# Cross attention and a top-2 expert layer: w1 split once into a DRAM scratch, and w2's halves side by side

## What was changed

w1 is no longer held in SBUF. It is read in eight pieces of 128x1024 during the attention of batches 0 to 2 (three, three, two). ScalarE copies a piece to its high part, GpSimd subtracts for the low part, and SyncE's queue stores both to a DRAM scratch. Later both halves of the expert's w1, 2 MB, are loaded for every tile into one of two buffers. w2's high and low parts stand next to each other, so that high x high and high x low of the second layer are one matmul of 512 columns: the first goes to the left half of a PSUM bank, the second to the right half. VectorE adds the right half first and then the left half.

```diff
+W1_PIECES = ((0, 1, 2), (3, 4, 5), (6, 7))
...
-        w1raw = place("w1raw", [P, E, DC, H])
-        w2hi = place("w2hi", [P, E, HC, D], F32R)
-        w2lo = place("w2lo", [P, E, HC, D], F32R)
+        w1split = nc.dram_tensor("w1_split", (E, P, 2, DC, H), F32)
+        w1stage = place("w1_stage", [P, 2, H])
+        w1halves = place("w1_halves", [P, 2, 2, H], F32R)
+        w2s = place("w2_split", [P, E, HC, 2, D], F32R)
...
-        w1hi = place("w1hi", [P, 2, DC, H], F32R)
-        w1lo = place("w1lo", [P, 2, DC, H], F32R)
+        w1t = place("w1_tile", [P, 2, 2, DC, H], F32R)
...
 # SyncE
+            def store_w1(k):
+                e, c = k // DC, k % DC
+                sp.wait_ge(s_w1lo, k + 1)
+                sp.dma_start(w1split[e, :, :, c, :], w1halves[:, k % 2, :, :].bitcast(F32)).then_inc(s_w1out[k % 2], 16)
+
+            def load_w1(t, r, first=False):
+                e = sp.value_load(table[0:1, 0, bass.ds(t, 1)], min_val=0, max_val=E - 1)
+                if not first:
+                    sp.wait_ge(s_h, HC * (t - 1))
+                sp.dma_start(w1t[:, r, :, :, :].rearrange("p k c h -> p (k c h)").bitcast(F32),
+                             w1split[bass.ds(e, 1), :, :, :, :].rearrange("a p k c h -> p (a k c h)")).then_inc(s_w1t[r], 16)
+
...
+                for k in W1_PIECES[b]:
+                    store_w1(k)
                 x1_out(b)
...
+            for r in range(2):
+                sp.wait_ge(s_w1out[r], 16 * E * DC // 2)
             sp.wait_ge(s_table, 1)
+            sp.wait_ge(s_kq, 4 * B)
+            sp.wait_ge(s_prod, 2 * B)
+            load_w1(0, 0, True)
+            sp.wait_ge(s_cross, 2 * B)
+            load_w1(1, 1, True)
...
+            def tile(t, r, turn):
+                if not (isinstance(t, int) and t == NT - 1):
+                    load_tile(t + 1, 1 - r, turn + r)
+                load_w1(t, r)
...
 # GpSimd
-            def split_w1(t, r, first=False):
...
-                e = pool.value_load(table[0:1, 0, bass.ds(t, 1)], min_val=0, max_val=E - 1)
-                pool.wait_ge(s_w1hi, 2 * t + 2)
...
-                for c in range(DC):
-                    nc.gpsimd.tensor_tensor(w1lo[:, r, c, :], w1raw[:, bass.ds(e, 1), c, :].rearrange("p a h -> p (a h)"),
-                                            w1hi[:, r, c, :].bitcast(F32), ALU.subtract).then_inc(s_w1lo, 1)
+            def split_w1(k):
+                pool.wait_ge(s_w1hi, k + 1)
+                nc.gpsimd.tensor_tensor(w1halves[:, k % 2, 1, :], w1stage[:, k % 2, :],
+                                        w1halves[:, k % 2, 0, :].bitcast(F32), ALU.subtract).then_inc(s_w1lo, 1)
...
-                    load_w1(b + 2)
+                if b < B - 1:
+                    for k in W1_PIECES[b]:
+                        split_w1(k)
                 if b == B - 1:
-                    split_w1(0, 0, True)
                     scatter(b - 1, (0,))
                 rsqrt(b, mv2, vare2, rstd2, nmr2, s_mv2, s_rstd2, s_xhat)
...
             def tile(t, r, turn):
-                split_w1(t + 1, 1 - r)
-                add_rows(t - 1, 1 - r)
...
+                add_rows(t, r)
...
 # ScalarE
+            def split_w1(k):
+                if k + 1 < E * DC:
+                    if k:
+                        act.wait_ge(s_w1lo, k)
+                    load_w1(k + 1)
+                act.wait_ge(s_w1in[k % 2], 16 * (k // 2 + 1))
+                if k >= 2:
+                    act.wait_ge(s_w1out[k % 2], 16 * (k // 2))
+                nc_act(w1halves[:, k % 2, 0, :], w1stage[:, k % 2, :], ACT.Copy).then_inc(s_w1hi, 1)
...
                 split_w2(4 * b + 2)
+                if b < B - 1:
+                    for k in W1_PIECES[b]:
+                        split_w1(k)
                 if b:
                     exp_gap(b - 1)
...
 # VectorE
-                    v.tensor_tensor(yk[:, s, :], ps[:, y_bank(t, s), 0:D], kb[:, bass.ds(e, 1), :].rearrange("p a d -> p (a d)"),
-                                    ALU.add).then_inc(s_yk, 1)
+                    v.tensor_tensor(yk[:, s, :], ps[:, y_bank(t, s), D:2 * D], kb[:, bass.ds(e, 1), :].rearrange("p a d -> p (a d)"),
+                                    ALU.add).then_inc(s_yp, 1)
+                for s in slots(t):
+                    dve.wait_ge(s_yp, chunks(t) + s + 1)
+                    v.tensor_tensor(yk[:, s, :], ps[:, y_bank(t, s), 0:D], yk[:, s, :], ALU.add).then_inc(s_yk, 1)
...
 # TensorE
-                pe.wait_ge(s_w1lo, 2 * t + 2)
+                pe.wait_ge(s_w1t[r], 16 * (turn + 1))
...
-                        mm(dst, hh, whi, start=(h == 0), stop=False)
-                        mm(dst, hh, wlo, start=False, stop=False)
-                        last = mm(dst, hl, whi, start=False, stop=(h == HC - 1))
+                        mm(ps[:, y_bank(t, s), :], hh, w2s[:, bass.ds(e, 1), h, :, :].rearrange("p a k d -> p (a k d)"),
+                           start=(h == 0), stop=False)
+                        last = mm(ps[:, y_bank(t, s), 0:D], hl, w2s[:, bass.ds(e, 1), h, 0, :].rearrange("p a d -> p (a d)"),
+                                  start=False, stop=(h == HC - 1))
```

More of the change, by code:

```diff
@@ L214, in log_bank @@
             return LOGL if b == B - 1 else LOG
-        s_cst, s_wqk, s_wvo, s_wr, s_b1, s_b2, s_w1 = [sem(n) for n in
-            ("rest_of_constants_in", "wq_wk_in", "wv_wo_in", "wr_br_in", "b1_in", "b2_in", "w1_in")]
+        s_cst, s_wqk, s_wvo, s_wr, s_b1, s_b2 = [sem(n) for n in
+            ("rest_of_constants_in", "wq_wk_in", "wv_wo_in", "wr_br_in", "b1_in", "b2_in")]
+        s_w1in = [sem(f"w1_stage_in{i}") for i in range(2)]
+        s_w1out = [sem(f"w1_halves_written{i}") for i in range(2)]
+        s_w1t = [sem(f"w1_tile_in{i}") for i in range(2)]
+        s_yp = sem("y_low_part_shifted")
         s_fwd = sem("forward_transform_in")
@@ L346, in _ @@
             load_tile(2, 0, 1)
+            load_w1(2, 0)
             load_tile(3, 1, 1)
+            load_w1(3, 1)
             load_tile(4, 0, 2)
+            load_w1(4, 0)
             sp.wait_ge(s_table, 2)
@@ L355, in _ @@
                 sp.wait_ge(s_scat[r], 16 * 2 * NI * (B // 2))
-            in_pairs(sp, load_tile, EARLY, ND - 1)
-            for t in range(ND, NT):
-                load_tile(t, t % 2, t // 2)
+            def tile(t, r, turn):
+                if not (isinstance(t, int) and t == NT - 1):
+                    load_tile(t + 1, 1 - r, turn + r)
+                load_w1(t, r)
+            load_tile(EARLY, EARLY % 2, EARLY // 2)
+            in_pairs(sp, tile, EARLY, ND - 2)
+            for t in range(ND - 1, NT):
+                tile(t, t % 2, t // 2)
         @block.gpsimd
@@ L368, in step @@
                 pool.wait_ge(s_pool, n[0])
-            def load_w1(e):
-                pool.dma_start(w1raw[:, e, :, :], w1[e].rearrange("(c p) h -> p c h", p=P)).then_inc(s_w1, 16)
             def rsqrt(b, src, v, r, m, ready, done, read):
@@ L417, in scatter @@
                             oob_is_err=True).then_inc(s_scat[r], 16)
-            def split_w1(t, r, first=False):
-                if first and t == 0:
-                    pool.wait_ge(s_table, 1)
-                e = pool.value_load(table[0:1, 0, bass.ds(t, 1)], min_val=0, max_val=E - 1)
-                pool.wait_ge(s_w1hi, 2 * t + 2)
-                if not first:
-                    pool.wait_ge(s_h, HC * (t - 1))
-                for c in range(DC):
-                    nc.gpsimd.tensor_tensor(w1lo[:, r, c, :], w1raw[:, bass.ds(e, 1), c, :].rearrange("p a h -> p (a h)"),
-                                            w1hi[:, r, c, :].bitcast(F32), ALU.subtract).then_inc(s_w1lo, 1)
+            def split_w1(k):
+                pool.wait_ge(s_w1hi, k + 1)
+                nc.gpsimd.tensor_tensor(w1halves[:, k % 2, 1, :], w1stage[:, k % 2, :],
+                                        w1halves[:, k % 2, 0, :].bitcast(F32), ALU.subtract).then_inc(s_w1lo, 1)
             step(nc.gpsimd.memset(mhalf[:, :, :], -0.5))
@@ L432, in _ @@
             rsqrt(0, mv, vare, rstd, nmr, s_mv, s_rstd, s_xn)
-            load_w1(0)
             rsqrt(1, mv, vare, rstd, nmr, s_mv, s_rstd, s_xn)
             fold_ctx(1)
-            load_w1(1)
             step(nc.gpsimd.memset(blank[:, :, :], 0.0))
@@ L479, in tile @@
             def tile(t, r, turn):
-                split_w1(t + 1, 1 - r)
-                add_rows(t - 1, 1 - r)
-            split_w1(1, 1, True)
+                add_rows(t, r)
             scatter(B - 2, (1,))
-            split_w1(2, 0)
-            split_w1(3, 1)
             scatter(B - 1)
@@ L492, in _ @@
             add_rows(0, 0, True)
-            split_w1(4, 0)
             pool.wait_ge(s_scat[1], 16 * 2 * NI * (B // 2))
[L495 to L502, removed]
+            in_pairs(pool, tile, 1, ND - 1)
+            for t in range(ND, NT):
                 add_rows(t, t % 2)
@@ L541, in split_w2, with load_w1 @@
                 e, h = k // 4, 2 * (k % 4)
```

(63 more changed lines are left out.)

## The computation

```python
x = x + xattn(layernorm(x), ctx, ctx, wq, wk, wv, wo)
# expert layer of width H = 1024, E = 4 experts, top K = 2
xf = layernorm(x).reshape(-1, 256)
topk_vals, topk_idx = top_k(xf @ wr + br, 2)
gates = softmax(topk_vals)
h = gelu(einsum('nd,edh->enh', xf, w1) + b1[:, None, :])
y = einsum('enh,ehd->end', h, w2) + b2[:, None, :]
c = einsum('eh,ehd->ed', gelu(b1), w2) + b2
out = einsum('nk,nkd->nd', gates, y_sel - c_sel + c.sum(axis=0))
x = x + out
```

## The kernel as it stood

| | |
|---|---|
| median time | 404.68 us |
| profiled execution: span | 401.4 us |
| PE / PEld busy | 353.8 / 327.6 us |
| VectorE / GpSimd / ScalarE busy | 334.4 / 258.3 / 176.4 us |
| PE busy, 0 to 50, 50 to 100, 100 to 150 us | 45.9, 49.6, 46.3 us |
| PE busy, 150 to 200 us | 36.4 us, granted clock 0.86 and 0.80 |
| PE busy, each 25 us from 200 to 350 us | 23.4 to 24.5 us |
| PE busy, 350 to 402 us | 33.0 us, granted clock 0.93 and 0.73 |
| cast of hidden to its high part, 200 to 350 us | 48 of 128x512, mean 1855 ns |
| GpSimd's w1 subtraction, 200 to 350 us | 24 of 128x1024, mean 2961 ns |
| y additions of VectorE, 200 to 350 us | 128x256, mean 420 ns |
| DMA moved | 34.70 MB, mean 86 GB/s; most in a slice 385 GB/s |

### Its profile

The page is one execution under the profiler, slowest core; times in us unless marked ns, Lnnn a source line. Parts: engine busy times, 40 slices in busy tenths (PEclk is TensorE's granted clock), DMA queues, the critical chain, the costliest instruction groups (busy, mean ns, idle before and its releaser), DMA issues.

```text
span 401.4 us, 8211 instructions
## 1 busy us (share of the span) xinstructions
PE 353.8 (88%) x2463; PEld 327.6 (82%) x2464; DVE 334.4 (83%) x693; ACT 176.4 (44%) x362; POOL 258.3 (64%) x255
## 2 busy tenths in 40 slices
PE   7899999999897995991999999999999999997950
PEld 7788688687694995991999989989899899986950
DVE  4548688697999999889789899999998999999750
ACT  1434565564255773523256444544445344540220
POOL 3460614648276888584586777867787678878541
PEclk9999999999999998797799999999999999998966
DMA  8960435346245420223533213321222112210200
GB/s 278 385 217 30 131 133 187 109 174 191 78 135 153 165 82 2 82 69 94 107 53 55 40 13 53 53 40 36 27 48 47 32 15 37 42 17 12 28 11 0
DMA packets 25820, 34.70 MB, mean 86 GB/s; under 512 B 2976, under 2 KB 22336, under 8 KB 25792
## 3 DMA queue, kind: packets, MB, share of 16 engines
q0 software_dynamic: 7664, 12.67, 15.2%
q1 hardware_dynamic: 13776, 17.48, 13.4%
q10 hardware_dynamic: 4352, 4.20, 3.6%
HBM read 22.17 MB, written 12.56 MB: 87 GB/s over the span
## 4 chain that ended last, share of the span: by engine, by line
PE 27%; POOL 23%; DVE 22%; issue 15%; DMA 7%; POOLq 2%; ACT 1%; SPq 1%; DVEq 0%; ACTq 0%
POOL w1lo L427 9%; PE banks L1181 7%; POOL out L474 5%; DVE hidden_lo L998 5%; POOL y_gated L465 4%; DVE hidden_hi L996 3%; PE banks L1156 3%; PE banks L1204 3%; DMA out<-y_gated,tokens_tile 2%; POOL rows_by_expert L414 2%; DVE row_shift L1053 2%; DVE table_f L899 1%; PE banks L1369 1%; PE banks L1370 1%; PE banks L1371 1%
## 5 line engine op out<-in xcount | busy, mean ns | idle before, releaser
L996 DVE CAST hidden_hi<-hidden 128x512 fp32r<-128x512 f32 (+1 forms) x76 | 101.8, 1340 | 1.6 <-ACT hidden L636 1.5
L427 POOL TENSOR_TENSOR w1lo<-w1raw,w1hi 128x1024 fp32r<-128x1024 f32 x38 | 99.2, 2872 | 3.2 <-ACT w1hi L614 2.8
L1369 PE MATMUL banks<-w2hi,hidden_hi 128*128 x280 | 81.4, 291 | 12.6 <-DVE y_shifted L1007 9.6
L1370 PE MATMUL banks<-w2lo,hidden_hi 128*128 x280 | 81.4, 291 | 0.0
L1371 PE MATMUL banks<-w2hi,hidden_lo 128*128 x280 | 81.2, 290 | 0.0
L1353 PE MATMUL banks<-xhat_hi,w1hi 128*128 128x256 f32 x256 | 74.5, 291 | 7.4 <-POOL w1lo L427 6.2
L636 ACT ACTIVATE hidden<-banks,b_tile 128x256 f32<-128x256 f32 x128 | 53.5, 472 | 55.6 <-PE banks L1355 45.1
L1354 PE MATMUL banks<-xhat_lo,w1hi 128*128 128x256 f32 x256 | 73.0, 285 | 0.0
L1355 PE MATMUL banks<-xhat_hi,w1lo 128*128 128x256 f32 x256 | 72.9, 285 | 0.0
L474 POOL DMA_INDIRECT out<-y_gated,tokens_tile x35 | 56.7, 1620 | 15.3 <-issue 15.3
L1369 PEld LDWEIGHTS banks<-w2hi,hidden_hi 128*128 128x128 f32 x280 | 55.5, 198 | 13.2 <-issue 13.2
(11 more groups left out here) (216 smaller groups left out, 671.1 us busy)
## 6 DMA issues: line engine op xcount, KB each, us to landing
rows_in<-rows_by_expert SPq DMA_DIRECT2D x16, 261.0 KB, 2.8
w1raw<-in_L_ffn_w POOLq DMA_DIRECT2D x4, 1024.0 KB, 6.3
w_stage<-in_L_ffn_w ACTq DMA_DIRECT2D x16, 256.0 KB, 3.2
x_ring<-in_x SPq DMA_DIRECT2D x4, 512.0 KB, 5.6
ctx_ring<-in_ctx SPq DMA_DIRECT2D x4, 512.0 KB, 4.6
residual_ring<-in_x SPq DMA_DIRECT2D x4, 512.0 KB, 8.1
out<-residual_ring SPq DMA_DIRECT2D x4, 512.0 KB, 2.6
rows_by_expert<-blank_row SPq DMA_DIRECT2D x6, 261.0 KB, 3.1
```

What stands on the lines that cost most here:

```text
L427: nc.gpsimd.tensor_tensor(w1lo[:, r, c, :], w1raw[:, bass.ds(e, 1), c, :].rearrange("p a h -> p (a h)"), w1hi[:, r, c, :].bitcast(F32), AL ...
L996: v.tensor_copy(hhi[:, r, two, 0:n], hs[:, two, 0:n]).then_inc(s_hhi, 1)
L1369: mm(dst, hh, whi, start=(h == 0), stop=False)
L1370: mm(dst, hh, wlo, start=False, stop=False)
```

## Measured

The edit cost 4.4% of the run time.

The changed kernel takes 423.19 us (median of 4 runs) against 404.78 us: 1.0443 times as long, 95% interval 1.0369 to 1.0516. It is slower, and outside the predicted range. Its profiled execution has a span of 420.1 us; TensorE is busy 353.7 us (353.8 before), VectorE 261.3 us (334.4), GpSimd 186.2 us (258.3), ScalarE 148.0 us (176.4). So TensorE has as much to do as before and waits 19 us longer for it, though every other engine has less.

What follows compares the result with a forecast made beforehand. With the subtractions out, TensorE was to bound the tile loop: 404.7 + 16 (front) - 15 (loop) - 13 (stretch from 125 to 200 us) - 6 (tail) = 387 us. Predicted: 388 us, range 375 to 402.

Steps and rivals of the forecast that it cites:

- The expected gain of the tile loop: Tile loop from tile 4 on: with the w1 subtractions out, 14 to 15 us less over 12 tiles.
- what held the loop before: Tile loop from tile 4: GpSimd's w1 subtractions, 5.32 us a tile, stall VectorE's casts; these two engines, not TensorE, set the limit.
- the stretch behind the first stage: From 125 to 200 us, where TensorE idled 14 of 50 us: 13 us less.
- the tail: End of the kernel, with its half tiles: 6 us less.
- batches 0 and 1 lose about 7 us each and batch 2 some 2 to 4: First stage: ScalarE's eight new copies stand ahead of copies that others need; 16 us more in all.
- a rate of 4 us a piece: First stage: each new ScalarE copy waits for GpSimd's subtraction of the piece before, about 4 us a piece.
- the tile loads have a tile's time to land and cost nothing: Tile loop: loads of 2 MB a tile each have over a tile's time to land; no cost in the sum.
- 180 GB/s: Tile loop: rate of the loads, 2 MB in 11.7 us, below the 385 GB/s that the first slices reached.
- 11.7 us against 12.97, over 12 tiles 14 to 15 us less: Tile loop: TensorE's 12.0 us of matmuls and transposes, less 0.3 us by the 512-column matmul, bounds a tile.
- its strongest way to the other side: Loads delay row loads and scattered additions 1.5 us a tile, front loses 22 us: about 411 us; chance of slower 0.11.
- the 512-column matmul: Second layer in the tile loop: estimated at 0.22 us, saving 0.3 us a tile.
- the second y addition, which the prediction took as covered: Tile loop: VectorE gains four additions of about 0.4 us in place of two, and stays below 10 us.

## Afterwards

### Why the prediction was wrong

**The main cause of the slowdown** is the split of w1 placed in the first stage, on ScalarE and GpSimd. The projection of the last batch starts 25.5 us later (84.5 to 110.0 us). With the scratch filled by DRAM copies of as many bytes, and the split left out on both engines, it started at 84.2 us, and the kernel took 0.9793 times the kernel before instead of 1.0443, about 26 us less. The expected gain of the tile loop, which could have paid for some of it, largely did not come: VectorE took 13.02 us a tile against 12.99, and TensorE went from tile 5 to tile 15 in 124.6 us against 127.7, 3.1 us less where 1.27 us a tile, about 13 us, were forecast.

**Right: what held the loop before.** The prediction said that GpSimd's w1 subtractions make VectorE's casts stand still, and that the two engines thus bound the loop. With the subtractions out, the mean cast of 128x512 fell from 1864 to 511 ns between 225 and 340 us, and no cast stood for 5 us. The section "SBUF: two separate sides" of the page SBUF — State Buffer of the Trainium skill says that GpSimd and some VectorE operations lock a shared port pair for a whole instruction. The traces agree: in the kernel before, a cast began at 270.17 us, 0.07 us behind a pair of subtractions of 5.32 us, and took 5.54 us.

**Right: the stretch behind the first stage, and the tail.** Forecast were 13 and 6 us less. By TensorE's transposes of a tile's rows, with which its work on a tile begins, the stretch from tile 0 to tile 5 became 12.4 us shorter, and that from tile 15 to the end 5.5 us.

**Wrong: "batches 0 and 1 lose about 7 us each and batch 2 some 2 to 4".** The step was a rate of 4 us a piece, from the subtraction alone. It left out that the third piece of a batch needs the slot of the first, whose store must land. ScalarE was held 12.7 us in batch 0: 3.4 us for the subtraction, 6.1 us for the store, the rest its own three copies. The two batches lost 25.5 us, not 14: TensorE waited 11.8 and 9.2 us for ScalarE's copies of the transform, and then ran the same matmuls 3.0 and 1.5 us slower. TensorE's granted clock fell from 1.00 to 0.50 in the first idle stretch, and the prediction had no term for that. With a third slot the last batch's projection started 5.8 us earlier, so the store is under a quarter of the loss; with the 4.5 us of the clock it leaves about 15 us for pieces that stand one after another in front of ScalarE's copies for the next transform (the two shares may overlap). Batch 2 and the routing added 6.6 us (the last early scatter was issued 32.1 us late).

**Wrong: the tile loads have a tile's time to land and cost nothing.** The sum compared 180 GB/s with the highest rate seen, and asked only whether the load itself is in time. It is. But the loads share the DMA engines with small transfers that others wait for. The two loads for tiles 0 and 1, 4 MB, were issued as the scatters landed: the last scatter took 7.98 us in place of 3.71, and the row load behind it 6.63 us; with the split left out tile 0 was still 13.5 us late. No run has these two loads moved, so their part is argued from the times. In the loop the scattered additions on the chain of waits take 8.7 to 9.8 us to land, and each tile's additions wait for those of the tile before. TensorE kept 11.8 us a tile only up to tile 9: VectorE's split of the tile's x came 4.2 us before TensorE needed it at tile 5, and with every tile later. With loads of 128 KB in place of 2 MB no addition took over 4.5 us, TensorE was busy 25.0 of 25 us, a tile took 11.84 us throughout, and the kernel 1.0218 times the kernel before. The section "Issuing engines are not separate DMA queues" of the page DMA: Bandwidth & Descriptors of the Trainium skill says that transfers from all engines run on the same 16 DMA engines and interleave. The runs agree: loads issued by SyncE slow additions issued by GpSimd.

So the term "11.7 us against 12.97, over 12 tiles 14 to 15 us less" was right about TensorE's floor (11.84 us) and wrong about what binds next. The prediction named this as its strongest way to the other side: tile loads delaying row loads and additions on shared queues by 1.5 us a tile and the front losing 22 us, with 411 us. The additions are issued from another queue than the loads, and are late all the same; VectorE's chain stayed 1.2 us a tile above the floor, and the front lost 40 us instead of 22. By TensorE's transposes the miss of 36 us adds up so: 24 us from tile 0's delay (40 against 16), and 12 us from the loop (3 us less where 15 were forecast); the stretch between them and the tail were within 1 us of their terms.

**Mis-sized: the 512-column matmul.** It was to save 0.3 us a tile. A 512-column and a 256-column matmul together take 0.35 us where three of 256 columns take 0.36: 16 times 0.01, 0.16 us a tile. TensorE's distance between tiles in which it never waits agrees: 11.94 us before, 11.79 us with the change. Its price was the second y addition, which the prediction took as covered. In the kernel before, with w1 left as it was, this part alone made the kernel 1.0282 times as long, 13.62 us a tile against 12.99, while GpSimd's wait for y grew from 1.8 to 2.5 us a tile. In the changed kernel it costs nothing that can be told: with w1's part alone the ratio was 1.0397 (1.0325 to 1.0469), which holds the full change's 1.0443. That fits a loop paced by the additions' landing, and not by y.

**Left open.** How the 25.5 us, less the store's 5.8 and the clock's 4.5, divide between ScalarE's own copies and its waits for GpSimd was not measured apart. Whether the first two tile loads alone delay tile 0 was not tried, nor whether a tile load cut into small transfers, or begun at another moment, lets the additions through.

### What to carry to other kernels

Work moved out of a loop is paid where others wait behind it in an engine's program order: here eight pieces in ScalarE's program order stopped a stage in which TensorE was 96% busy. A large transfer should be asked not only whether it arrives in time, but which small transfer on a serial chain it makes late; the average bandwidth says nothing of that. Follow the loop by the engine that bounds the time as well as by the one that waits: here VectorE's steps showed no gain while TensorE ran four distances at its floor. When a loop's binding wait is taken away, list the next one by its latency under the new traffic, and check a merge that lengthens a dependent step against the loop that passes through that step.

### What the runs showed that was not expected

- Scattered additions of 128 rows land in at most 4.5 us beside tile loads of 128 KB, and in up to 10.1 us beside loads of 2 MB, at a mean DMA share of only 0.65 to 0.74 from 225 to 350 us.
- As many bytes written to the scratch in the first stage by DRAM-to-DRAM copies, 16 of 512 KB with 10.4 us to landing, left the projection of the last batch where it was (84.2 us).
- Two matmuls, of 512 and of 256 columns, take 0.35 us, and three of 256 columns 0.36 us: with these operands the time goes by the columns, and fewer weight loads saved next to nothing.
- Two changes that cost 1.0282 and 1.0397 alone cost 1.0443 together, since w1's part moved the loop's wait to the additions, where the added y step no longer counts.
- An idle stretch has a second price: after 11.8 us without work TensorE's granted clock was 0.50 in place of 1.00, and the matmuls up to the next projection took 7.34 us in place of 4.34.
